# The last expert layer's bias: from a three-row matmul in TensorE's accumulation to an addition on VectorE

## The chip, the cores and the metric

The kernel runs on one core of a Trainium2 chip. The metric is the device time of one execution in microseconds, as the median of several runs. The profile is that of one execution; its times are counted from the first instruction.

## What is computed

The reference takes x of 4 x 512 rows with 256 channels, normalizes the rows to xn, and returns x + attention(xn) + experts(xn). The attention is a differential one (16 heads, head dimension 8, two score maps for each head, an RMS norm of their difference, a projection). The experts are a mixture of 8, of which each row uses its two with the highest gate weight:

```python
gate_weights = jax.nn.softmax(gate_logits, axis=-1)
topv, topi = jax.lax.top_k(gate_weights, TOPK)          # TOPK = 2
h = gelu(einsum('bsd,ndh->nbsh', x, W1) + b1)           # D = 256, H = 512
h = gelu(einsum('nbsh,nhf->nbsf', h, W2) + b2)
eo = einsum('nbsf,nfd->nbsd', h, W3) + b3
out = einsum('nbsd,bsn->bsd', eo, comb)                 # comb: topv at topi
```

The change is about the term b3: each row of an expert's output gets b3 of that expert, and the whole is then multiplied by the row's gate weight.

## The kernel before, in words

Everything is one program with one instruction stream for each engine, and semaphores between them. It has four stages.

1. Start, to about 96 us: the norm, Q/K projections split in three bf16 parts (GpSimd makes the third part at line 563, in turns with VectorE's line 947), the routing on VectorE, and the stores of these to HBM. GpSimd also splits b3 in three bf16 parts here, with four small operations (lines 567 to 573) between the others. SP stores them as `bias_rows` (line 475), and ScalarE waits for `bias_saved` before its first weight load (line 778).
2. Attention, to about 393 us: 32 units, led by TensorE, ScalarE's exponentials and VectorE's maxima.
3. The projection and the change to the experts, to about 429 us. SP loads W3 and the last of W1 into buffers that the attention has freed (lines 491 and 494), then the three bias parts into three partitions of `vbuf` (line 496), and then writes `sums` in five DMAs as the projection's rows come (lines 501 and 503). VectorE's first two copies of W2 wait for these (`sums_in`, line 1135), since they go to the buffer that is being saved.
4. The experts, 39 tiles of 128 rows of one expert each, in 19 pairs and a last single one (`tile_loop`, line 375). The rows of a tile are gathered by index and its results are added to `sums` by index. A last DMA brings `sums` to the output (line 505).

In stage 4 each engine runs its own order, written out by hand:

- TensorE (`experts`, line 1364): for pair i it transposes the next pair's first tile (line 1325), does layer 2 of tile (i, 0), transposes the next pair's second tile, does layer 2 of (i, 1), then layer 1 of the next pair's first tile and layer 3 of (i, 0), then layer 1 of the next second tile and layer 3 of (i, 1). Layers 1 and 2 are line 1332; layer 3 is line 1353 (the bias) and line 1355. Matmuls are fp32, but the bias matmul is bf16: a block of ones of three partitions times the three parts of the expert's bias gives the same bias in each of the 128 rows.
- ScalarE: the two activations (line 840), and `rows_out` (line 847), which takes layer 3's result from PSUM, multiplies it by the rows' gate weights (the scale of the activation) and puts it in `ybuf`. It signals `y_ready`, and may write `ybuf` again once the scatter of two tiles ago has ended (`rows_free`).
- VectorE (`experts`, line 1119): copies the next pair's transposed rows (line 1111) and copies the expert's W1 and W2 to fixed places (line 1117), as the layers before free them.
- GpSimd: for each pair two gathers for the pair after next (`gather`, index copy at line 659, DMA at line 662) and two scatters that add a tile's rows to `sums` (`add_rows`, index copy at line 669, DMA at line 673). It waits for the end of every scatter before the next step, and each scatter waits for `y_ready`.

Of the kernel before, what the change touches and what calls it, by code (L numbers as in the profile page):

```python
# [31 lines left out]
P = 128  # L32
# [24 lines left out]
def build(nc, x, Wqkv, Wproj, lq1, lk1, lq2, lk2, W1, b1, W2, b2, W3, b3, Wg, bg, out):  # L57
# [31 lines left out]
    sums = scratch("sums", [N + P, D], F32)  # L89
    bias_rows = scratch("bias_rows", [3, NE, D], BF16)  # L90

    with ExitStack() as ctx:
# [23 lines left out]
        def in_big(n, dtype=F32):  # L116
# [44 lines left out]
        lam_e = in_big(2)  # L161
        bias_in = in_big(D)
        bias_r = in_big(D)
        bias_p = in_big(3 * D, BF16).rearrange("p (c n) -> p c n", c=3)
        minus1 = in_big(2 * T, BF16)
# [38 lines left out]
            "p (r k h e) -> p r k h e", r=2, k=KB, h=4)  # L204
        b3_sb = vbuf[0:3, 0:NE * D // 2].bitcast(BF16)
        assert NE * D // 2 <= v_words + 2 * KB * 4 * 32
        mx = sb("mx", [P, 2, 4, KB], F32)
# [57 lines left out]
        lam_exp = sem("lam_exp")  # L265
        bias_step = sem("bias_step")
        bias_parts = sem("bias_parts")
        bias_saved = sem("bias_saved")
        xn_saved = sem("xn_saved")
# [37 lines left out]
        y_ps = sem("y_ps")  # L307
        y_ready = sem("y_ready")
        added = sem("added")
        rows_free = sem("rows_free")  # L310
# [97 lines left out]

        W_IN = 16 * (3 + 1 + 4 + 3 + 1)
        CONSTS = 17  # L410
# [9 lines left out]
        def _(sp):  # L420
# [51 lines left out]
            for k in range(4):  # L472
                sp.wait_ge(stacked[k], 16 * 3 * B)
            sp.wait_ge(bias_parts, 1)
            sp.dma_start(bias_rows.rearrange("c e n -> e c n"), bias_p[0:NE]).then_inc(bias_saved, 16)

# [13 lines left out]
            for e in range(NE):  # L490
                sp.dma_start(w3v[:, e, :, :], W3[e].rearrange("(k p) n -> p k n", p=P)
                             ).then_inc(w3_in, 16)
                if e >= NE - late_experts:
                    sp.dma_start(w1v[:, e], W1[e].rearrange("(k p) n -> p k n", p=P)).then_inc(w3_in, 16)
            sp.wait_ge(bias_saved, 16)
            sp.dma_start(b3_sb, bias_rows.rearrange("c e n -> c (e n)")).then_inc(b3_in, 16)

# [13 lines left out]
        def _(pool):  # L511
# [44 lines left out]

            bs = Steps(pool, bias_step)
            nb = slice(0, NE)
            n = 0
            for b in range(B):  # L560
                for f in range(4):
                    pool.wait_ge(part1, n + 1)
                    pool.tensor_tensor(parts[:, n % 4, 2, :], rest[:, n % 2, :], parts[:, n % 4, 1, :],
                                       ALU.subtract).then_inc(part2, 1)
                    n += 1
                if b == 0:
                    bs.then_wait(pool.tensor_copy(bias_p[nb, 0, :], bias_in[nb, :]))
                if b == 1:
                    bs.then_wait(pool.tensor_tensor(bias_r[nb, :], bias_in[nb, :], bias_p[nb, 0, :],
                                                    ALU.subtract))  # L570
                if b == 2:
                    bs.then_wait(pool.tensor_copy(bias_p[nb, 1, :], bias_r[nb, :]))
            pool.tensor_tensor(bias_p[nb, 2, :], bias_r[nb, :], bias_p[nb, 1, :], ALU.subtract
                               ).then_inc(bias_parts, 1)


# [89 lines left out]
            def add_rows(i, q):  # L666
# [3 lines left out]
                ix.wait()  # L670
                pool.wait_ge(y_ready, 2 * i + q + 1 + 2)
                pool.sem_inc(pool_on, 1)
# [25 lines left out]
        def _(act):  # L698

            act.dma_start(bgb, bg.rearrange("(o n) -> o n", o=1).broadcast_to([P, NE])).then_inc(w_in, 16)  # L700
            for a, v in enumerate((lq1, lk1, lq2, lk2)):
                act.dma_start(lam_in[:, a, :], v.rearrange("(o n) -> o n", o=1).broadcast_to([P, HD])
                              ).then_inc(w_in, 16)
            act.dma_start(bias_in[0:NE, :], b3).then_inc(w_in, 16)
            for l, v in enumerate((b1, b2)):
# [66 lines left out]
            def load_weights(i, r):  # L772

                if r == 0:
                    act.wait_ge(rt, RT_STEPS)
                    act.wait_ge(slots_ready, 1)
                    act.wait_ge(xn_saved, 16 * 2)
                    act.wait_ge(bias_saved, 16)
                    act.wait_ge(slot_zero, 16)
# [85 lines left out]
        def _(dve):  # L865
# [248 lines left out]
            def copy_w(l, q, e):  # L1114

                w, now, n = ((w1_sb, w1_now[q], KC * H), (w2_sb, w2_now[:, q], HC * H))[l]
                dve.tensor_copy(now, w[:, bass.ds(e * n, n)]).then_inc(w_ready[l], 1)  # L1117

            def experts(i, pair, ahead):
                e = [expert_of(dve, i + 1, q) for q in ahead]  # L1120
                for q in ahead:
                    dve.wait_ge(l_ps[0], 2 * i + q + 1)
                    copy_xT(i + 1, q)
                    copy_w(0, q, e[q])
                for q in ahead:
                    dve.wait_ge(l_ps[1], 2 * i + q + 1)
                    copy_w(1, q, e[q])

            dve.wait_ge(w12_in, 16 * 3 * (UNITS // 4))
            dve.wait_ge(w3_in, 16 * (NE + late_experts))  # L1130
            e = [expert_of(dve, 0, q) for q in range(2)]
            for q in range(2):
                copy_xT(0, q)
                copy_w(0, q, e[q])
            dve.wait_ge(sums_in, 16 * (B + 1))
            for q in range(2):
                copy_w(1, q, e[q])
# [4 lines left out]
        def _(pe):  # L1142
# [175 lines left out]
            pe.wait_ge(w3_in, 16 * (NE + late_experts))  # L1318
            pe.wait_ge(b3_in, 16)
            pe.transpose(bank[7][:, 0:2 * NE * HC], b12[:, :], ident[0:2 * NE * HC, 0:2 * NE * HC]).then_inc(b12T_ps, 1)  # L1320
# [26 lines left out]
            def layer3(i, q):  # L1347
# [4 lines left out]
                y = bank[6 + q][:, 0:D]  # L1352
                pe.matmul(y, onesb[0:3, :], b3_sb[:, bass.ds(e * D, D)], start=True, stop=False)  # L1353
                for k in range(HC):
                    mm = pe.matmul(y, hT[1][:, q, k, :], w3_sb[:, bass.ds((e * HC + k) * D, D)],  # L1355
                                   start=False, stop=(k == HC - 1))
                mm.then_inc(y_ps, 1)
# [42 lines left out]
```

## Time and profile before

| what | value |
|---|---|
| median of 3 runs | 743.61 us (743.26 to 744.35) |
| span of the profiled execution | 742.2 us (no separate total time is stated for it) |
| TensorE busy, matmuls | 679.7 us, 92% |
| VectorE busy | 408.6 us, 55% |
| ScalarE busy | 348.3 us, 47% |
| GpSimd busy | 347.0 us, 47% |
| mean granted TensorE clock | 0.977 of 2.4 GHz |
| GpSimd, scatter DMA instructions (line 673) | 39, 64.4 us |
| VectorE, weight copies of 128x2048 (line 1117) | 39, 47.6 us |

The busy times are sums over the whole span; they say little about a stage, since each stage has another leader. The span leaves out what lies around the first and the last instruction. A matmul's record includes the way through the array, so that records of matmuls that follow each other overlap; the distance from start to start is what one costs.

### The profile page before, as it was taken

How to read it: one execution, taken by the hardware profiler on the slowest of the kernel's cores; microseconds unless marked ns; L12 is line 12 of the kernel's file. 1: busy time of each engine (PE TensorE's matmuls, PEld its weight loads, DVE VectorE, ACT ScalarE, POOL GpSimd, SP SyncE). 2: the span in 40 equal slices, each digit the busy share in tenths (PEclk: the TensorE clock that was granted, in tenths of full speed). 3: DMA queues.
4: the chain of work that ended last, by engine and by line, in shares of the span. 5: the costliest groups of instructions: out<-in, count | busy, mean ns of one | idle time of the engine just before them, and what ended most of it. 6: DMA issues, size and time to landing. Idle time of an engine off the chain costs nothing.

```text
span 742.2 us, 18185 instructions
## 1 busy us (share of the span) xinstructions
PE 679.7 (92%) x5378; PEld 490.8 (66%) x5411; DVE 408.6 (55%) x874; ACT 348.3 (47%) x830; POOL 347.0 (47%) x554
## 2 busy tenths in 40 slices
PE   0999579999999999999986899999999999999991
PEld 0555345555555555555533799999999999999990
DVE  5676888888888888888847522332223322233210
ACT  0332257766666666666673142333333433334330
POOL 9343045555555555555566324344443444444421
PEclk9999889999999999999998999999999999999997
DMA  5469622313132313232117611212212122121124
GB/s 174 159 220 314 197 80 61 100 58 100 58 100 58 100 58 96 63 88 70 56 41 255 231 28 30 35 28 42 35 29 35 28 42 35 28 35 28 35 24 127
DMA packets 55997, 62.79 MB, mean 85 GB/s; under 512 B 7191, under 2 KB 48247, under 8 KB 55942
## 3 DMA queue, kind: packets, MB, share of 16 engines
q1 hardware_dynamic: 40662, 41.33, 17.5%
q0 software_dynamic: 8704, 10.37, 8.7%
q10 hardware_dynamic: 6608, 10.81, 4.7%
q8 instruction: 11, 0.18, 0.1%
q14 instruction: 12, 0.10, 0.0%
HBM read 39.84 MB, written 24.33 MB: 86 GB/s over the span
## 4 chain that ended last, share of the span: by engine, by line
PE 84%; DVE 7%; DMA 3%; issue 2%; ACT 2%; SPq 1%; POOL 0%; DVEq 0%; ACTq 0%; POOLq 0%
PE bank L1332 28%; PE bank L1224 11%; PE bank L1167 11%; PE bank L1355 10%; PE bank L1211 9%; PE bank L1169 4%; PE bank L1181 3%; PE bank L1234 2%; PE bank L1311 2%; PE bank L1243 1%; DVE mx L911 1%; PE bank L1325 1%; PE bank L1353 1%; DMA sums<-d_all,idx 1%; DVE big L882 1%
## 5 line engine op out<-in xcount | busy, mean ns | idle before, releaser
L911 DVE TENSOR_REDUCE mx<-bank 128x1 f32<-128x384 f32 (+3 forms) x352 | 207.7, 636 | 42.8 <-PE bank L1169 41.3
L805 ACT ACTIVATE shared<-bank 128x512 f32<-128x512 f32 (+1 forms) x352 | 180.2, 553 | 86.0 <-PE bank L1211 48.5
L840 ACT ACTIVATE d_all<-bank,b12T 128x128 f32<-128x128 f32 x312 | 89.1, 369 | 151.0 <-PE bank L1332 151.0
L1332 PE MATMUL bank<-d_all,x_all 128*128 128x128 f32 x1248 | 145.7, 275 | 0.1
L1332 PEld LDWEIGHTS bank<-d_all,x_all 128*128 128x128 f32 x1248 | 142.4, 192 | 0.4 <-ACT d_all L840 0.4
L1167 PE MATMUL bank<-shared,big 125*128 125x384 bf16 (+3 forms) x512 | 129.1, 303 | 9.9 <-DVE mx L911 8.1
L626 POOL TENSOR_SCALAR_AFFINE_SELECT shared<-shared 128x512 f32<-128x512 f32 x128 | 80.8, 639 | 93.7 <-ACT shared L805 92.7
L1111 DVE COPY d_all<-bank 128x256 f32<-128x256 f32 x39 | 16.6, 425 | 174.5 <-PE bank L1325 174.5
L1211 PE MATMUL bank<-big,shared 128*128 128x256 bf16 (+3 forms) x480 | 110.3, 297 | 1.4 <-ACT shared L805 0.9
L1169 PE MATMUL bank<-causal,identb 128*128 128x128 bf16 x512 | 98.7, 221 | 0.0
L1167 PEld LDWEIGHTS bank<-shared,big 125*128 125x128 bf16 x512 | 49.4, 98 | 70.3 <-DVE mx L911 60.5
L1224 PE MATMUL bank<-shared,vbuf 128*32 128x512 f32 (+3 forms) x1024 | 95.1, 444 | 0.8 <-POOL shared L626 0.8
L673 POOL DMA_INDIRECT sums<-d_all,idx x39 | 64.4, 1652 | 45.5 <-ACT d_all L847 24.0
L1355 PE MATMUL bank<-shared,d_all 128*128 x312 | 77.8, 392 | 0.0
L1211 PEld LDWEIGHTS bank<-big,shared 128*128 128x128 bf16 x512 | 45.7, 98 | 40.5 <-ACT shared L805 16.5
L662 POOL DMA_INDIRECT xg<-xn_rows,idx x39 | 50.9, 1304 | 32.6 <-POOL idx L659 31.4
L1117 DVE COPY x_all<-big 128x2048 f32 x39 | 47.6, 1224 | 30.3 <-PE bank L1332 30.0
L1355 PEld LDWEIGHTS bank<-shared,d_all 128*128 128x128 f32 x312 | 56.1, 189 | 10.7
L1169 PEld LDWEIGHTS bank<-causal,identb 128*128 128x128 bf16 x512 | 50.6, 99 | 9.8 <-issue 1.4
L591 POOL DMA_INDIRECT slot_rows<-pair_now,at_now x32 | 31.9, 998 | 25.5 <-POOL pair_now L588 23.8
L1332 PE MATMUL bank<-d_all,outT 128*128 128x128 f32 x320 | 40.2, 280 | 1.5 <-DVE outT L1117 1.5
L1332 PEld LDWEIGHTS bank<-d_all,outT 128*128 128x128 f32 x320 | 38.4, 196 | 1.7 <-DVE d_all L1111 1.7
(161 smaller groups left out, 683.7 us busy)
## 6 DMA issues: line engine op xcount, KB each, us to landing
big<-in_L_ffn_W ACTq DMA_DIRECT2D x16, 512.0 KB, 3.7
big<-q_stack SPq DMA_DIRECT2D x64, 96.0 KB, 2.2
shared<-k_stack SPq DMA_DIRECT2D x64, 96.0 KB, 2.2
shared<-in_L_ffn_W SPq DMA_DIRECT2D x8, 512.0 KB, 8.1
q_stack<-big SPq DMA_DIRECT2D x8, 384.0 KB, 3.1
k_stack<-big SPq DMA_DIRECT2D x8, 384.0 KB, 3.3
x_all<-in_L_attn_x SPq DMA_DIRECT2D x4, 512.0 KB, 9.1
q_stack<-big SPq DMA_DIRECT2D x8, 256.0 KB, 3.2
```

The source lines that it names most:

```text
L626: pool.affine_select(out=diag, in_=diag, compare_op=ALU.is_ge, fill=0.0, base=0, pattern=[[0, 4], [1, P]], channel_multiplier=-1).then_inc ...
L662: pool.indirect_dma_start(out=xg[:, q, :], out_offset=None, in_=xn_rows, in_offset=bass.IndirectOffsetOnAxis(ap=idx[:, q, :], axis=0)).the ...
L673: pool.indirect_dma_start(out=sums, out_offset=bass.IndirectOffsetOnAxis(ap=idx[:, 2, :], axis=0), in_=ybuf[:, q, :], in_offset=None, comp ...
L805: act.activation(pt[kb][:, h0:h0 + heads, :], src, ACT.Exp, scale=SCALE).then_inc(exp_done, 2 if last and n == M_AT - 1 else 1)
L840: ins = act.activation(hT[layer][:, q, c, :], bank[2 * layer + q][:, c * P:(c + 1) * P], ACT.Gelu, bias=b12T[:, bass.ds((layer * NE + e) * ...
L911: dve.tensor_reduce(mx[:, r % 2, h0:h0 + heads, t], src, X, ALU.max).then_inc(s_read, 2 if first and n == O_AT - 1 else 1)
L1167: pe.matmul(o, q_ring[0:MAX_AT, r, h0 + c, t * P:(t + 1) * P], k_ring[0:MAX_AT, r, (h0 + c) % 2, 0:w], start=True, stop=False)
L1169: mm = pe.matmul(o[:, t * P:(t + 1) * P], identb[:, :], causal[:, :], start=False, stop=True)
L1211: mm = pe.matmul(B_BANKS[n % 3][:, c * w:(c + 1) * w], k_ring[:, r, (h0 + c) % 2, kb * P:(kb + 1) * P], q_ring[:, r, h0 + c, kb * P:T], st ...
L1224: mm = pe.matmul(V_BANKS[r % 2][32 * hh:32 * hh + 32, kb * P:T], v_unit[:, r // 2, kb, hh, :], pt[kb][:, hh, :], start=(kb == 0), stop=(kb ...
L1332: mm = pe.matmul(o[:, c * P:(c + 1) * P], w[:, k * H + c * P:k * H + (c + 1) * P], rows[:, k, :], start=(k == 0), stop=(k == chunks - 1))
L1355: mm = pe.matmul(y, hT[1][:, q, k, :], w3_sb[:, bass.ds((e * HC + k) * D, D)], start=False, stop=(k == HC - 1))
```

## The change

The fp32 bias of all experts is held in every partition: SP loads b3 from HBM with a broadcast to 128 partitions, 8 KB in each, into the freed `vbuf`. The preparation of three bf16 parts is gone from GpSimd, with its store and the waits for it, and TensorE no longer waits for the bias. Layer 3 is its four matmuls. ScalarE's `rows_out` is as before and now writes weight times product. VectorE then adds weight times bias to `ybuf` in one `scalar_tensor_tensor` for each tile, at the end of its step for the pair, and signals `y_biased`, for which GpSimd's scatter now waits instead of `y_ready`. VectorE waits for the bias load once, before its first copies of W2. It reads two more expert numbers per pair.

```diff
-        b3_sb = vbuf[0:3, 0:NE * D // 2].bitcast(BF16)
+        b3_all = vbuf[:, 0:NE * D]
...
-            sp.wait_ge(bias_parts, 1)
-            sp.dma_start(bias_rows.rearrange("c e n -> e c n"), bias_p[0:NE]).then_inc(bias_saved, 16)
...
-            sp.wait_ge(bias_saved, 16)
-            sp.dma_start(b3_sb, bias_rows.rearrange("c e n -> c (e n)")).then_inc(b3_in, 16)
+            sp.dma_start(b3_all, b3.rearrange("e n -> (e n)").rearrange("(o n) -> o n", o=1).broadcast_to([P, NE * D])
+                         ).then_inc(b3_in, 16)
...
-                if b == 0:
-                    bs.then_wait(pool.tensor_copy(bias_p[nb, 0, :], bias_in[nb, :]))
-                if b == 1:
-                    bs.then_wait(pool.tensor_tensor(bias_r[nb, :], bias_in[nb, :], bias_p[nb, 0, :],
-                                                    ALU.subtract))
-                if b == 2:
-                    bs.then_wait(pool.tensor_copy(bias_p[nb, 1, :], bias_r[nb, :]))
-            pool.tensor_tensor(bias_p[nb, 2, :], bias_r[nb, :], bias_p[nb, 1, :], ALU.subtract
-                               ).then_inc(bias_parts, 1)
...
-                pool.wait_ge(y_ready, 2 * i + q + 1 + 2)
+                pool.wait_ge(y_biased, 2 * i + q + 1)
...
-            act.dma_start(bias_in[0:NE, :], b3).then_inc(w_in, 16)
...
-                    act.wait_ge(bias_saved, 16)
...
+            def add_bias(i, q, e):
+
+                y = ybuf[:, q, :]
+                dve.wait_ge(y_ready, 2 * i + q + 1 + 2)
+                dve.scalar_tensor_tensor(out=y, in0=b3_all[:, bass.ds(e * D, D)],
+                                         scalar=column(slot_sb, 2 * i + q)[:, 1:2], in1=y,
+                                         op0=ALU.mult, op1=ALU.add).then_inc(y_biased, 1)
+
             def experts(i, pair, ahead):
+                own = [expert_of(dve, i, q) for q in pair]
                 e = [expert_of(dve, i + 1, q) for q in ahead]
...
                     copy_w(1, q, e[q])
+                for q in pair:
+                    add_bias(i, q, own[q])
...
             dve.wait_ge(sums_in, 16 * (B + 1))
+            dve.wait_ge(b3_in, 16)
...
-            pe.wait_ge(b3_in, 16)
...
-                pe.matmul(y, onesb[0:3, :], b3_sb[:, bass.ds(e * D, D)], start=True, stop=False)
                 for k in range(HC):
                     mm = pe.matmul(y, hT[1][:, q, k, :], w3_sb[:, bass.ds((e * HC + k) * D, D)],
-                                   start=False, stop=(k == HC - 1))
+                                   start=(k == 0), stop=(k == HC - 1))
```

## Rows read from the trace of the kernel before

**Rows 1.** The page: the chain that ended last, by line.

```profile
PE bank L1332 28%; PE bank L1224 11%; PE bank L1167 11%; PE bank L1355 10%; PE bank L1211 9%; PE bank L1169 4%; PE bank L1181 3%; PE bank L1234 2%; PE bank L1311 2%; PE bank L1243 1%; DVE mx L911 1%; PE bank L1325 1%; PE bank L1353 1%; DMA sums<-d_all,idx 1%; DVE big L882 1%
```

**Rows 2.** Windows, 480 to 600 us: busy by engine, granted clock, DMA share, GB/s.

```profile
480.00:600.00 120.00, 120.00 (x916) 112.46 (x915) 34.67 (x47) 43.63 (x143) 52.09 (x62) 1.00 0.22 35
```

**Rows 3.** Timeline, TensorE in one pair: start, length, what, xcount.

```profile
563.96 1.95 PE L1332 MATMUL bank<-d_all,dT_b 128*128 128x128 f32 x16
...
565.84 0.28 PE L1353 MATMUL bank<-vbuf,onesb 3*128 x1
...
566.05 1.99 PE L1355 MATMUL bank<-shared,d_all 128*128 x8
...
567.88 0.38 PE L1325 MATMUL bank<-ident,xg 128*128 128x128 f32 x2
...
575.46 1.95 PE L1332 MATMUL bank<-d_all,outT 128*128 128x128 f32 x16
```

**Rows 4.** Timeline, ScalarE and VectorE in the same pair; idle time before.

```profile
562.12 1.14 ACT L840 ACTIVATE d_all<-bank,b12T 128x128 f32<-128x128 f32 x4 [0.62 <-PE bank L1332]
...
564.28 0.47 ACT L847 ACTIVATE d_all<-bank,slot_sb 128x256 f32<-128x256 f32 x1 [1.01 <-PE bank L1355]
...
568.20 0.47 ACT L847 ACTIVATE d_all<-bank,slot_sb 128x256 f32<-128x256 f32 x1 [1.02 <-PE bank L1355]
...
575.79 1.23 DVE L1117 COPY x_all<-big 128x2048 f32 x1 [1.54 <-PE bank L1332]
```

**Rows 5.** Timeline, GpSimd in the same pair, and its gathers as a group.

```profile
565.64 1.64 POOL L673 DMA_INDIRECT sums<-d_all,idx  x1 [0.90 <-ACT d_all L847]
...
570.86 1.58 POOL L673 DMA_INDIRECT sums<-d_all,idx  x1 [0.90 <-POOL idx L669]
...
576.32 1.61 POOL L662 DMA_INDIRECT xg<-xn_rows,idx  x1 [0.83 <-POOL idx L659]
...
581.05 1.62 POOL L673 DMA_INDIRECT sums<-d_all,idx  x1 [0.90 <-ACT d_all L847]
...
L662 POOL DMA_INDIRECT xg<-xn_rows,idx x39: 981/1047/1910, 413.7 to 701.3; - x39
```

**Rows 6.** Groups by line, VectorE's scalar_tensor_tensor: min/median/max ns, first and last start.

```profile
L987 DVE SCALAR_TENSOR_TENSOR big<-big x1: 293/293/293, 83.1 to 83.1; 128x128 f32<-128x128 f32 x1
...
L1050 DVE SCALAR_TENSOR_TENSOR a<-bank,neglam,rsum x17: 483/484/486, 100.3 to 395.8; 128x256 f32<-128x256 f32 x17
```

**Rows 7.** Timeline, one of the late pairs.

```profile
687.67 0.47 ACT L847 ACTIVATE d_all<-bank,slot_sb 128x256 f32<-128x256 f32 x1 [1.01 <-PE bank L1355]
...
690.26 1.64 POOL L673 DMA_INDIRECT sums<-d_all,idx  x1 [0.90 <-POOL idx L669]
...
695.41 2.32 POOL L673 DMA_INDIRECT sums<-d_all,idx  x1 [0.90 <-POOL idx L669]
...
696.42 1.23 DVE L1117 COPY x_all<-big 128x2048 f32 x1
```

**Rows 8.** Line 662, the gathers' time from issue to landing.

```profile
DMA to landing us min/median/max: 2.7/2.8/3.7
```

**Rows 9.** Line 1088, a VectorE operation beside one of GpSimd's.

```profile
L1088 DVE TENSOR_TENSOR rms<-rinv x4: 224/360/1094, 393.8 to 404.4; 128x64 f32<-128x64 f32 x4
```

**Rows 10.** Timeline, the last three tiles: row-out of tile 36, scatters of 36 and 37.

```profile
718.18 0.47 ACT L847 ACTIVATE d_all<-bank,slot_sb 128x256 f32<-128x256 f32 x1 [0.89 <-PE bank L1355]
...
719.43 1.56 POOL L673 DMA_INDIRECT sums<-d_all,idx  x1 [5.66 <-ACT d_all L847]
...
724.49 1.56 POOL L673 DMA_INDIRECT sums<-d_all,idx  x1 [0.89 <-POOL idx L669]
```

**Rows 11.** Windows and timeline where the experts begin.

```profile
417.00:421.00 4.00, 3.56 (x17) 2.78 (x15) 2.09 (x5) 0.00 (x0) 0.00 (x0) 1.00 0.52 165
...
424.46 2.36 DVE L1117 COPY x_all<-big 128x2048 f32 x2 [0.26 <-DMA sums<-x_all]
...
429.19 3.65 PEld L1332 LDWEIGHTS bank<-d_all,x_all 128*128 128x128 f32 x32 [0.36 <-ACT d_all L840]
```

More of the change, by code:

```diff
@@ L89, in build @@
     sums = scratch("sums", [N + P, D], F32)
-    bias_rows = scratch("bias_rows", [3, NE, D], BF16)
     with ExitStack() as ctx:
@@ L161, in build @@
         lam_e = in_big(2)
-        bias_in = in_big(D)
-        bias_r = in_big(D)
-        bias_p = in_big(3 * D, BF16).rearrange("p (c n) -> p c n", c=3)
         minus1 = in_big(2 * T, BF16)
@@ L204, in build @@
             "p (r k h e) -> p r k h e", r=2, k=KB, h=4)
-        b3_sb = vbuf[0:3, 0:NE * D // 2].bitcast(BF16)
-        assert NE * D // 2 <= v_words + 2 * KB * 4 * 32
+        b3_all = vbuf[:, 0:NE * D]
+        assert NE * D <= v_words + 2 * KB * 4 * 32
         mx = sb("mx", [P, 2, 4, KB], F32)
@@ L265, in build @@
         lam_exp = sem("lam_exp")
-        bias_step = sem("bias_step")
-        bias_parts = sem("bias_parts")
-        bias_saved = sem("bias_saved")
         xn_saved = sem("xn_saved")
@@ L308, in build @@
         y_ready = sem("y_ready")
+        y_biased = sem("y_biased")
         added = sem("added")
@@ L407, in column @@
             return v[:, bass.ds(j, 1)].rearrange(f"p o y {' '.join(names)} -> p (o y) {' '.join(names)}")
-        W_IN = 16 * (3 + 1 + 4 + 3 + 1)
+        W_IN = 16 * (3 + 1 + 4 + 2 + 1)
         CONSTS = 17
@@ L554, in _ @@
             pool.wait_ge(w_in, W_IN)
-            bs = Steps(pool, bias_step)
-            nb = slice(0, NE)
             n = 0
```

## The prediction

> **What bounds the kernel now.** I read the chain of waits by line first. Its largest share is line 1332, layers 1 and 2 of the experts [rows 1]; the rest of the expert part's chain is line 1355, layer 3. The windows then say how full TensorE is there: from 480 to 600 us it is busy for 120.00 of 120.00 us, with a granted clock of 1.00, its 2.4 GHz level [rows 2]. So whatever leaves TensorE's queue in the loop shortens the loop, unless something hidden becomes the bound. The timeline of one pair shows what would leave: the bias matmul of line 1353 starts at 565.84 and the first matmul of line 1355 at 566.05; there is no gap on either side [rows 3]. The rest of the reading is about the three engines that must keep up with a faster TensorE: ScalarE's row-out and VectorE's weight copies [rows 4], and GpSimd's chain of two gathers and two adding scatters for each pair [rows 5].
>
> The median of the runs is 743.6 us. The profiled execution has a span of 742.2 us; the sum is made against that span, and the 1.4 us between them is carried over unchanged.
>
> **TensorE, the gain.** Each of the 39 tiles loses one matmul. Its record says 0.28 us, but records overlap: the slot is the distance to the next start, 566.05 - 565.84 = 0.21 us [rows 3]. It could be less if the weight load of line 1355 now comes out in the open; line 1332 goes 16 matmuls in 1.88 us (563.96 to 565.84), 0.12 us each, with a weight load before each, so at worst about 0.11 of the 0.21 us stays. I take 0.21 since the 16 before it hide such loads at their own pace. The last three tiles end differently (below): the 37 slots up to tile 36 count, 37 x 0.21 = 7.8 us.
>
> **VectorE, the added link.** `scalar_tensor_tensor` on 128x256 fp32: the same operation with one source in PSUM took 0.484 us, and one of half the length with both in SBUF 0.293 us [rows 6]. The new one lies between; I take 0.45 plus 0.05 us for one more hop, 0.5 us. In the loop that lies beside TensorE. What is queued behind its two waits is the next pair's copying. The second tile's rows are out at 568.20 + 0.47 = 568.67, where VectorE now already copies xT. After the change the bias follows (to 569.2), then the reads of expert numbers (four instead of two per pair; the trace has no row of them, between nothing and 2.4 us together by the 0.62 us of idle time that ScalarE's row at 562.12 leaves for one such read), then xT and the first weight copy, 1.1 us: done between 570.3 and 572.7. Layer 1 needs that at 575.46 [rows 3, 4]. Cover of 2.8 us is left, so this costs nothing. ScalarE's reuse of the row buffer waits for the scatter before; that one comes one pair earlier, and 0.5 us vanishes in it.
>
> **GpSimd, the near-bound.** Its scatters at 565.64 and 581.05 both came 0.9 us after a row-out, so their distance is TensorE's period, 15.42 us [rows 4, 5]. But it waited hardly at all: the same 0.90 us of idle time stands before the scatter of 570.86, which waited only for GpSimd's own index copy. Its own chain is nearly as long as the period. Part of it is not its own: the first gather lasts 1.61 us, beginning at 576.32 inside VectorE's copy of 575.79 to 577.02, and later ones outside such a copy 1.05 us. Without this stretch the chain is 15.41 - 0.56 = 14.85 us. TensorE's new period is 15.42 - 2 x 0.21 = 15.00 us. GpSimd keeps up by 0.15 us, if nothing new stretches it. Late pairs show what happens when it lags: the scatter of 695.41 took 2.32 instead of 1.6 us and ended at 697.73, right after VectorE's copy of 696.42 to 697.65 [rows 7]. Its next steps then count from the end of a copy, which TensorE paces: it locks to TensorE, with a lag from row-out to scatter of 690.26 - 688.14 = 2.12 us instead of 0.89. In the changed kernel the same lock puts the end of the second scatter 697.73 - 688.14 - 0.21 = 9.4 us after the row-out; from there to the next pair's scatter it is 581.05 - (570.86 + 1.58) - 0.56 = 8.05 us; less the period of 15.0 the lag is 2.4 us. Does such a lag reach TensorE? The gather at 576.32 lands 2.8 us (at most 3.7) later, at 579.1 to 580.0 [rows 8]; its transposes come one period after 567.88, at 583.3 [rows 3]. Of that 3.3 to 4.2 us the three slots that vanish in between take 0.6 and the lag 1.5; 1.2 to 2.1 us are left. So it costs nothing in the likeliest case.
>
> VectorE's new operation can also meet GpSimd. Plain arithmetic of the two gets in each other's way: a 128x64 `tensor_tensor` of line 1088 took 1.09 us at its longest, beside GpSimd's part of the same stage, and 0.22 alone [rows 9]. Whether it also holds up a scatter or gather no row shows; that is rival 1.
>
> The Trainium skill, page "SBUF — State Buffer", section "Who interferes with whom", has it as a rule that a VectorE instruction with two SBUF inputs contends with a GpSimd instruction that reads SBUF. By that rule, with line 1088 the trace agrees.
>
> **The tail.** GpSimd's last three scatters follow each other serially. The first, tile 36, waited for the row-out at 718.18 + 0.47 and started at 719.43 [rows 10]; the rest hangs on it. So the end moves by TensorE's 7.8 us forward and one added link of 0.5 us back. Tile 37's scatter came 5.1 us later, held by the one before it and not by its rows; 38's likewise.
>
> **Loading the bias.** 1.05 MB go to 128 partitions in place of 12 KB, on SP's queue behind the weights and ahead of the five writes of `sums`. From 417 to 421 us the DMA engines move 165 GB/s at a share of 0.52, so 317 GB/s full: 3.3 us of traffic, of which the idle share takes up 1.9 in this window alone. VectorE's first layer-2 copy waited 0.26 us for `sums` at 424.46 and took 1.2; TensorE needs it at 429.19, where it waited for ScalarE [rows 11]. Even 3.3 us late fits into the 3.5. Cost nothing; if reading one row 128 times is half as fast, 3 us more delay, mostly absorbed, at worst 3. The start: GpSimd's four small bias operations sit between its waits for VectorE, SP's store and ScalarE's `bias_saved` wait end before any unit needs them. Nothing.
>
> **Sum.** 742.2 - 7.8 + 0.5 = 734.9 us of span; median 743.6 - 7.3 = 736.3 us.
>
> **Rivals.**
> (1) Slower: GpSimd becomes the bound. If both bias additions of a pair, 0.45 us each, hold up its scatter or gather, its period is 14.85 + 0.90 = 15.75 us. The lag grows by 0.75 a pair, uses up its room (about 2.6 us from a first lag of 1.4) in four pairs, and then TensorE waits ahead of line 1325 in the other 13 of GpSimd's 17 loop passes: 13 x 0.75 = 9.8 us back. 736.3 + 9.8 = 746.1 us. It decides at a GpSimd period of 15.56 us (7.3 / 13 above 15.00). For it: the 0.15 us of room. Against: the two additions start right after row-outs, when GpSimd mostly waits for a landing, and the lock above.
> (2) The same in part: 15.3 us a pair. Room for eight pairs, then 9 x 0.3 = 2.7 us back: 739.0 us.
> (3) The slot is not worth its length, line 1355's weight load comes out: 37 x 0.10 = 3.7 - 0.5, 740.4 us. Against: line 1332 hides them.
> (4) The bias load delays the first layer 2 by up to 3 us: 739.3 us.
> (5) The change does more: with a slot of 0.23 us (0.02 of the wait for a weight load going too) and a link of 0.3 us, 37 x 0.23 - 0.3 = 8.2 us, 735.4 us.
>
> **How the numbers follow.** Forecast 0.68; (1) 0.05; (2) 0.10; (3) 0.08; (4) 0.04; (5) 0.05. Predicted 736.3 us. The range takes in the forecast's own bounds (link 0.3 to 0.7, slot 0.20 to 0.22, runs 0.5 apart) and reaches over (5), (2) and (4) and to the edge of (3): 734.8 to 740.3. A measurement of this kernel tells about 0.2% (1.5 us) from no change; only (1), and an extreme of (2) to (4), falls short of that gain: faster 0.90, same 0.06, slower 0.04.
>
> **What would show it.** Line 1353 gone, line 1355 starting 0.12 us after the last of line 1332; a period of 15.00 us between row-outs; no idle time of TensorE ahead of line 1325; VectorE's new operation 0.42 to 0.48 us and ending at once after row-out; GpSimd's scatter up to 2.5 us after row-out without growing further; scatter 36 near 712.2. Wrong: TensorE waiting for a gather (then 1 or 2), slots of 0.2 us left before line 1355 (3), a wait for `sums` or the bias past 427 us (4).

## The result: slower, 752.1 us

The changed kernel is 1.2% slower. It takes 752.1 us (751.49 to 752.17, 4 runs) against 743.4 us for the kernel before on the same chip: a ratio of 1.0119 [1.0105, 1.0133]. Forecast were 736.3 us and a range to 740.3. The profiled execution took 752.17 us, with a span of 750.4 us; 742.2 us was the span before.

The page of the changed kernel: busy time by engine, the chain by line, and two groups by line.

```profile
PE 666.9 (89%) x5339; PEld 483.5 (64%) x5372; DVE 430.4 (57%) x913; ACT 348.7 (46%) x830; POOL 357.4 (48%) x550
...
DMA sums<-d_all,idx 20%; PE bank L1215 11%; PE bank L1158 11%; PE bank L1202 9%; POOL xg L643 4%; PE bank L1172 4%; PE bank L1160 4%; PE bank L1322 3%; PE bank L1225 2%; POOL idx L650 2%; PE bank L1185 2%; PE bank L1302 2%; PE bank L1234 1%; POOL idx L640 1%; DVE big L861 1%
...
L1102 DVE SCALAR_TENSOR_TENSOR d_all<-vbuf,slot_sb,d_all 128x256 f32<-128x256 f32 x39 | 18.9, 485 | 119.7 <-ACT d_all L826 119.7
...
L650 POOL COPY idx<-token_i 128x1 int32 (+1 forms) x39 | 17.9, 459 | 51.0 <-DMA sums<-d_all,idx 50.8
```

Before, layers 1 and 2 led the chain with 28% and the scatters' landing had 1% [rows 1]. Now the landing has 20% and layers 1 and 2 (now line 1322) have 3%. TensorE is busy for 12.8 us less, and the kernel is slower. The other lines that moved: layer 3 is line 1344, the transposes 1315, row-out 826, the gather 643 with its index copy 640, the scatter 654 with its index copy 650, the copies of xT and weights 1090 and 1096.

Windows, 500 to 600 us of the changed kernel: PE, PEld, DVE, ACT and POOL busy, granted clock, DMA share, GB/s.

```profile
500.00:600.00 100.00, 90.54 (x712) 85.95 (x711) 34.39 (x49) 33.61 (x109) 46.80 (x49) 1.00 0.19 31
```

TensorE was full [rows 2]; now 9.5 of 100 us are empty, at the same granted clock of 1.00. The waits of the changed kernel between 430 and 735 us say for what: us in total, times, longest.

```profile
DVE d_all L1090 <- issue: 38.1, 14, 2.8
POOL sums L654 <- POOL idx L650: 32.0, 36, 1.0
PEld bank L1315 <- DMA xg<-xn_rows,idx: 26.6, 15, 2.0
...
PE bank L1315 <- DMA xg<-xn_rows,idx: 20.8, 14, 1.6
POOL sums L654 <- DVE d_all L1102: 9.8, 2, 6.1
```

The transposes wait for the gathers' landing, 14 times for some 1.5 us. Only 2 scatters waited for the new addition.

The period, from row-out to row-out of the pairs' first tiles, was 15.42 or 15.43 us before in each of 17 pairs. Now it is 14.61, 14.61, 14.62, and then 16.1 to 16.5 (mean 16.38) for 13 pairs; the last three are 14.61, 15.29 and 8.73, 1.2 us below those before. So the books: the first row-out comes 1.1 us earlier, three fast pairs give 2.4 us, thirteen slow ones take 12.4, the last three give 1.2. That is 7.7 us later at the last row-out of these, and 8.2 us at the end of the span. (The first row-out falls anywhere from 438.8 to 441.3 us in the 14 kernels here, so the 1.1 us are not put down to the change.)

**How it begins.** The timeline of the changed kernel where the first slow pair starts: start, length, what, and idle time before.

```profile
473.20 1.63 POOL L654 DMA_INDIRECT sums<-d_all,idx  x1 [0.89 <-POOL idx L650]
...
478.42 1.23 DVE L1096 COPY x_all<-big 128x2048 f32 x1
...
478.50 3.20 POOL L654 DMA_INDIRECT sums<-d_all,idx  x1 [0.89 <-POOL idx L650]
...
480.12 1.50 DVE L1096 COPY x_all<-big 128x2048 f32 x1 [0.48 <-PE bank L1322]
...
488.59 0.44 PE L1315 MATMUL bank<-ident,xg 128*128 128x128 f32 x2 [1.60 <-DMA xg<-xn_rows,idx]
```

The second scatter of the pair takes 3.20 us instead of 1.6. It began 0.08 us after VectorE's copy of a weight and ended at 481.70, 0.08 us after the end of the next such copy (480.12 + 1.50). It is not the only step that was stretched: the second scatter of the pair before took 2.69 us. The lag from a pair's first row-out to its scatter grew from 1.6 to 2.3, 3.7 and 5.8 us. The gathers come late with it, and at 488.59 TensorE waits for one for the first time.

**How it stays.** One later pair, the same view.

```profile
569.96 1.00 POOL L643 DMA_INDIRECT xg<-xn_rows,idx  x1 [0.83 <-POOL idx L640]
...
570.70 0.44 PE L1315 MATMUL bank<-ident,xg 128*128 128x128 f32 x2 [1.55 <-DMA xg<-xn_rows,idx]
...
572.05 1.64 POOL L654 DMA_INDIRECT sums<-d_all,idx  x1 [0.89 <-POOL idx L650]
...
575.91 1.22 DVE L1096 COPY x_all<-big 128x2048 f32 x1
576.04 1.13 POOL L650 COPY idx<-token_i 128x1 int32 x1 [2.36 <-DMA sums<-d_all,idx]
578.06 2.19 POOL L654 DMA_INDIRECT sums<-d_all,idx  x1 [0.89 <-POOL idx L650]
...
578.66 1.50 DVE L1096 COPY x_all<-big 128x2048 f32 x1 [1.54 <-PE bank L1322]
...
583.00 0.43 POOL L640 COPY idx<-token_i 128x1 int32 x1 [2.76 <-DMA sums<-d_all,idx]
...
587.09 0.44 PE L1315 MATMUL bank<-ident,xg 128*128 128x128 f32 x2 [1.56 <-DMA xg<-xn_rows,idx]
...
588.43 1.62 POOL L654 DMA_INDIRECT sums<-d_all,idx  x1 [0.90 <-POOL idx L650]
...
589.70 0.43 DVE L1090 COPY d_all<-bank 128x256 f32<-128x256 f32 x1 [2.79 <-issue]
```

Read it as a circle. The scatter of 572.05 lands, and GpSimd's next index copy starts at 576.04, inside VectorE's copy of 575.91 to 577.13. It takes 1.13 instead of 0.19 us and ends at 577.17. The scatter behind it meets the second copy and takes 2.19 instead of 1.6; an index copy takes 0.43 instead of 0.18 beside an addition. Together 0.94 + 0.6 + 0.25 = 1.8 us. GpSimd's chain with nothing in its way is 14.61 us long in the pair shown under e3, so a pair takes 16.4: 588.43 - 572.05 = 16.38. Why it repeats is read from this timeline: since TensorE now starts each pair when a gather lands, its layers, and with them VectorE's copies, come at fixed distances behind GpSimd's own steps. So the copies fall on the same steps in the next pair.

**What TensorE gained.** The timeline of TensorE, changed kernel:

```profile
578.34 1.95 PE L1322 MATMUL bank<-d_all,outT 128*128 128x128 f32 x16
580.13 1.89 PE L1344 MATMUL bank<-shared,d_all 128*128 x8
581.86 1.95 PE L1322 MATMUL bank<-d_all,dT_b 128*128 128x128 f32 x16
```

Layer 1 and layer 3 of a tile now take 581.86 - 578.34 = 3.52 us from start to start. Before they took 3.92 (a like row at 560.04, to 563.96). That is 0.40 us for each tile and not the slot of 0.21: the 16 matmuls ahead went from 1.88 [rows 3] to 1.79 us, the 8 behind from 567.88 - 566.05 = 1.83 [rows 3] to 1.73. Twice 0.40 makes TensorE's own period 15.42 - 0.81 = 14.61 us.

**The end.** The timeline of tile 36 in the changed kernel:

```profile
726.48 0.47 ACT L826 ACTIVATE d_all<-bank,slot_sb 128x256 f32<-128x256 f32 x1 [0.49 <-PE bank L1344]
...
727.11 0.49 DVE L1102 SCALAR_TENSOR_TENSOR d_all<-vbuf,slot_sb,d_all 128x256 f32<-128x256 f32 x1 [6.36 <-ACT d_all L826]
...
728.36 1.56 POOL L654 DMA_INDIRECT sums<-d_all,idx  x1 [3.73 <-DVE d_all L1102]
```

The added link is 727.60 - 726.95 = 0.65 us, of which 0.16 is the hop.

### The profile page after: what moved, and what is told of

Its sections match the earlier page's. It is cut to its first block, busy times and chain, and to the rows that moved or that the text cites. A ratio compares the mean times of both kernels' runs of the same rounds, so it can differ in the third digit from the quotient of the medians.

```text
span 750.4 us, 18336 instructions
## 1 busy us (share of the span) xinstructions
PE 666.9 (89%) x5339; PEld 483.5 (64%) x5372; DVE 430.4 (57%) x913; ACT 348.7 (46%) x830; POOL 357.4 (48%) x550
## 4 chain that ended last, share of the span: by engine, by line
PE 50%; DMA 21%; issue 9%; POOL 8%; DVE 6%; POOLq 2%; ACT 1%; DVEq 0%; ACTq 0%
DMA sums<-d_all,idx 20%; PE bank L1215 11%; PE bank L1158 11%; PE bank L1202 9%; POOL xg L643 4%; PE bank L1172 4%; PE bank L1160 4%; PE bank L1322 3%; PE bank L1225 2%; POOL idx L650 2%; PE bank L1185 2%; PE bank L1302 2%; PE bank L1234 1%; POOL idx L640 1%; DVE big L861 1%
## 5 line engine op out<-in xcount | busy, mean ns | idle before, releaser
L654 POOL DMA_INDIRECT sums<-d_all,idx x39 | 74.4, 1907 | 42.7 <-POOL idx L650 32.9
L1102 DVE SCALAR_TENSOR_TENSOR d_all<-vbuf,slot_sb,d_all 128x256 f32<-128x256 f32 x39 | 18.9, 485 | 119.7 <-ACT d_all L826 119.7
L1344 PE MATMUL bank<-shared,d_all 128*128 x312 | 73.7, 380 | 1.4 <-ACT d_all L819 1.4
L1202 PEld LDWEIGHTS bank<-big,shared 128*128 128x128 bf16 x512 | 45.7, 98 | 40.6 <-ACT shared L784 16.5
L1096 DVE COPY x_all<-big 128x2048 f32 x39 | 50.9, 1307 | 24.2 <-PE bank L1322 23.9
L643 POOL DMA_INDIRECT xg<-xn_rows,idx x39 | 41.8, 1072 | 32.8 <-POOL idx L640 31.5
L1090 DVE COPY d_all<-bank 128x256 f32<-128x256 f32 x39 | 16.5, 424 | 64.0 <-issue 38.1
L650 POOL COPY idx<-token_i 128x1 int32 (+1 forms) x39 | 17.9, 459 | 51.0 <-DMA sums<-d_all,idx 50.8
```

What stands on the lines that cost most here:

```text
L643: pool.indirect_dma_start(out=xg[:, q, :], out_offset=None, in_=xn_rows, in_offset=bass.IndirectOffsetOnAxis(ap=idx[:, q, :], axis=0)).the ...
L654: pool.indirect_dma_start(out=sums, out_offset=bass.IndirectOffsetOnAxis(ap=idx[:, 2, :], axis=0), in_=ybuf[:, q, :], in_offset=None, comp ...
L1202: mm = pe.matmul(B_BANKS[n % 3][:, c * w:(c + 1) * w], k_ring[:, r, (h0 + c) % 2, kb * P:(kb + 1) * P], q_ring[:, r, h0 + c, kb * P:T], st ...
```

## The experiments

Ratios are to the kernel before on the same chip, whose median was 742.6 to 743.5 us.

**e1: no addition.** The changed kernel without its new link.

```diff
-                pool.wait_ge(y_biased, 2 * i + q + 1)
+                pool.wait_ge(y_ready, 2 * i + q + 1 + 2)
...
-                own = [expert_of(dve, i, q) for q in pair]
...
-                for q in pair:
-                    add_bias(i, q, own[q])
```

> The changed kernel without the bias in layer 3 at all: no matmul, no addition on VectorE, the scatter waits for the row-out again (the output lacks b3). Main theory (GpSimd's serial chain of two gathers and two scatters is the bound, about 14.8 us a pair by itself against TensorE's 14.61, and collisions with VectorE's weight copies add to it): better than the changed kernel but not TensorE's own pace, 14.7 to 15.5 us a pair with TensorE waiting for gathers in later pairs, 731 to 742 us. Rival A (the late VectorE starves TensorE of operands) and rival B (the added link of 0.5 us for each tile is what lengthens GpSimd's chain): both 14.61 us a pair, 728 us.

748.9 us, ratio 1.0071 [1.0048, 1.0095]. All theories missed: removing the matmul, with nothing in its place, already makes the kernel slower. The periods are 14.61 four times, then 16.1 to 16.3. The timeline shows the same two collisions without any addition.

```profile
573.10 1.22 DVE L1096 COPY x_all<-big 128x2048 f32 x1
...
573.45 0.91 POOL L650 COPY idx<-token_i 128x1 int32 x1 [2.54 <-DMA sums<-d_all,idx]
...
575.25 2.19 POOL L654 DMA_INDIRECT sums<-d_all,idx  x1 [0.89 <-POOL idx L650]
...
575.86 1.50 DVE L1096 COPY x_all<-big 128x2048 f32 x1 [1.53 <-PE bank L1319]
...
584.09 0.44 PE L1312 MATMUL bank<-ident,xg 128*128 128x128 f32 x2 [1.36 <-DMA xg<-xn_rows,idx]
```

The additions, their link and their value reads, which are all gone here, account for the rest, 1.0119 - 1.0071 or some 3.5 us.

**e2: no value reads.** The additions stay, but their expert numbers are constants.

```diff
-                own = [expert_of(dve, i, q) for q in pair]
+                own = [0, 0]
```

> The changed kernel, but VectorE reads no expert numbers for the bias: it always adds that of expert 0 (which changes the output), so its next copies start about 1.4 us earlier. Main theory: the collisions move, the period changes, but GpSimd stays the bound: 14.8 to 16 us a pair, 732 to 747 us. Rival A: TensorE is fed in time again, 14.61 us, 728 us. Rival B: nothing changes, the link is still there: 16.4 us, 751 to 753 us.

751.0 us, ratio 1.0104 [1.0078, 1.0129]. The reads are worth about 1 us by the medians, and the intervals of the two kernels overlap. VectorE's 2.8 us between an addition and the next xT copy shrink to 1.45, but the lock comes without them: 14.6 five times, then 16.3 to 16.4. The theory that put the time on the reads is out. The time lies in the range of rival B, the link, and above that of the main theory; e1, which has no link and is slow as well, shows that the link is not what makes the lock.

**e3: copies of two columns.** The additions and the reads stay; VectorE's weight copies in the loop are as good as gone.

```diff
-                dve.tensor_copy(now, w[:, bass.ds(e * n, n)]).then_inc(w_ready[l], 1)
+                m = 2 if part else n
+                dve.tensor_copy(now[:, 0:m], w[:, bass.ds(e * n, m)]).then_inc(w_ready[l], 1)
```

> The changed kernel, but inside the loop VectorE's weight copies copy 2 columns instead of 1024 or 2048, so that tiles after the first use wrong weights (the output differs); reads, waits and the bias addition stay. Main theory: without the copies GpSimd's chain has its own length, 14.7 to 14.9 us a pair, still just above TensorE's 14.61: 731 to 733 us. Rival B: the link stays and so does the period, 16.4 us, 751 to 753 us. Rival A: the 2.8 us of reads ahead of the transposed rows' copy stay, so the period stays above 15.5 us, over 742 us.

729.4 us, ratio 0.9809 [0.9785, 0.9834], somewhat below the main theory's range; 14.61 us in each of 17 pairs, and TensorE waits for no gather. GpSimd's timeline, with nothing stretched:

```profile
560.16 1.63 POOL L654 DMA_INDIRECT sums<-d_all,idx  x1 [0.89 <-POOL idx L650]
564.23 0.18 POOL L650 COPY idx<-token_i 128x1 int32 x1 [2.44 <-DMA sums<-d_all,idx]
565.31 1.58 POOL L654 DMA_INDIRECT sums<-d_all,idx  x1 [0.89 <-POOL idx L650]
569.60 0.18 POOL L640 COPY idx<-token_i 128x1 int32 x1 [2.72 <-DMA sums<-d_all,idx]
...
574.77 1.62 POOL L654 DMA_INDIRECT sums<-d_all,idx  x1 [0.89 <-POOL idx L650]
```

From first scatter to first scatter its own chain takes 14.61 to 15.20 us over 16 pairs, 14.75 on average. It can just not keep up with 14.61, but the lag that this adds up to, 16 x 0.14 = 2.2 us, stays hidden: from row-out to scatter it goes from 1.6 to 3.8 us. With the long copies of VectorE gone the whole gain is there.

**e4: gathers under the scatters, in their old pair.** The gather for the pair after next is issued while a scatter is in flight.

```diff
-                for q in range(2):
-                    gather(i + 2, q)
                 for q in range(2):
-                    add_rows(i, q)
+                    add_rows(i, q, i + 2)
...
+                if ahead is not None:
+                    gather(ahead, q)
                 pool.wait_ge(added, 16 * (2 * i + q) + 16)
```

> The changed kernel with GpSimd's order altered: each gather is issued while the scatter before it is in flight, so its chain is about 4 us shorter for a pair; nothing else. Main theory: TensorE is the bound in every pair at 14.61 us, total 728 to 730 us. Rival A: VectorE is as late as before, 16.4 us, 750 to 753 us. Rival B: as the main theory at most; the link lies beside TensorE too.

838.5 us, ratio 1.1287 [1.1261, 1.1313]: a miss, and my mistake. Each gather now stands behind the scatter's wait for the row-out of its pair, and the next transposes follow that layer 3 at once. The gather was issued at 568.37 and TensorE had waited 4.12 us for it at 571.21, with a period of 20.6 us. Part of that is TensorE's clock: the granted clock from 450 to 800 us is 0.91, and the 32 matmuls of line 1321 behind the wait take 4.88 us where the next 32 take 3.74.

**e6: gathers one pair earlier.** As e4, but three pairs are gathered ahead of the loop.

```diff
-            for i in range(2):
+            for i in range(3):
...
-            with pool.Fori(0, NT // 2 - 2) as i:
+            with pool.Fori(0, NT // 2 - 3) as i:
...
+                    add_rows(i, q, i + 3)
```

> The changed kernel with GpSimd's order altered the other way: each gather is issued one pair earlier than in the changed kernel, in the time in which the scatter before it is in flight, instead of ahead of the two scatters. Main theory (GpSimd's chain with its collisions with VectorE's copies, 16.2 to 16.4 us a pair, is the bound, against TensorE's 14.61): the chain becomes about 4 us shorter, TensorE is the bound in every pair at 14.61 us, total 727 to 731 us. If collisions alone, wherever the copies meet GpSimd, held TensorE, it would stay above 745 us.

728.6 us, ratio 0.9805 [0.9789, 0.9821]: the version that beats both kernels. 14.61 us in each of 17 pairs. VectorE's copies, reads and additions are those of the changed kernel, so it was not VectorE being late that held TensorE there. GpSimd's timeline:

```profile
559.68 1.60 POOL L654 DMA_INDIRECT sums<-d_all,idx  x1 [3.99 <-DVE d_all L1101]
...
567.51 2.59 POOL L643 DMA_INDIRECT xg<-xn_rows,idx  x1 [0.79 <-POOL idx L640]
...
574.29 1.60 POOL L654 DMA_INDIRECT sums<-d_all,idx  x1 [3.99 <-DVE d_all L1101]
```

A gather still takes 2.59 us beside a copy, and nothing follows from it: before each pair's scatter GpSimd has 4 us of idle time and waits for VectorE's addition, which TensorE paces.

**e5: the same order in the kernel before** (the diff of e6).

> The kernel before with the same altered order of gathers. Main theory: TensorE was already the bound there at 15.42 us a pair, so nothing is gained: 741 to 744 us. If GpSimd's chain was part of the bound before, it is faster than 740 us.

743.05 us, ratio 1.0002 [0.9992, 1.0011], period 15.42: the kernel before was bound by TensorE in its loop, as the prediction says.

**e7: the changed kernel with a matmul put back.** Three rows of zeros stand where the bias matmul stood.

```diff
+                pe.matmul(y, zerob[:, 0:P], zerob[:, bass.ds(e + P, D)], start=True, stop=False)
...
-                                   start=(k == 0), stop=(k == HC - 1))
+                                   start=False, stop=(k == HC - 1))
```

> The changed kernel with the addition on VectorE, and in front of the four matmuls of layer 3 again a matmul of the size and type of the removed one, of zeros by zeros, so that TensorE has the work of before. Main theory: TensorE is back at 15.42 us a pair, GpSimd's chain again just keeps up in most pairs, so the kernel with more work is faster than the changed one: 743 to 747 us. If the added operation on VectorE, its wait and its reads were what costs, it stays at 752 us or rises to 755.

743.97 us, ratio 1.0018 [1.0009, 1.0028], period 15.42. With all of its additions the kernel gets 8 us faster by more work on TensorE, since then a gather is never late.

**e10: copies cut in four.**

```diff
-                dve.tensor_copy(now, w[:, bass.ds(e * n, n)]).then_inc(w_ready[l], 1)
+                m = n // 4
+                for c in range(4):
+                    ins = dve.tensor_copy(now[:, c * m:(c + 1) * m], w[:, bass.ds(e * n + c * m, m)])
+                ins.then_inc(w_ready[l], 1)
```

> The changed kernel with each of VectorE's weight copies issued as four copies of a quarter, the same data in all. It asks whether GpSimd is held for the length of one VectorE instruction. If so, a GpSimd step can start between quarters: a step delayed by 1.0 us now waits at most 0.3 us or so for each, VectorE's copies get somewhat longer in total, GpSimd's chain comes to 14.8 to 15.9 us a pair: 732 to 748 us. If GpSimd is held for as long as any copy stands in VectorE's queue, the period stays at 16.4 us or grows with the longer copies: 751 us or more.

744.8 us, ratio 1.002 [0.9999, 1.0041]: 7 us better than the changed kernel, but the pairs take anything from 14.61 to 19.1 us. The longest of them began here:

```profile
539.08 4.34 POOL L654 DMA_INDIRECT sums<-d_all,idx  x1 [0.89 <-POOL idx L650]
...
539.21 2.76 DVE L1098 COPY x_all<-big 128x512 f32 x8
```

Index copies are held for less (their mean is 0.24 us, where the changed kernel has 0.36), but a scatter that meets eight quarters in a row is held through all of them and ends 1.45 us after the last. I had expected a wait of 0.3 us for each step. A cut doesn't bound the hold if the pieces stand back to back.

**What one small matmul costs: e8, e9, e11, e12.** The 0.40 us for each tile needed a price of their own. e8 and e9 are e5 with another bias matmul; e11 and e12 are e6 with a matmul of zeros of 128 rows ahead of layer 3.

e8, two of them:

```diff
                 pe.matmul(y, onesb[0:3, :], b3_sb[:, bass.ds(e * D, D)], start=True, stop=False)
+                pe.matmul(y, onesb[0:3, :], b3_sb[:, bass.ds(e * D, D)], start=False, stop=False)
```

> The kernel before with the altered order of gathers and its bias matmul issued twice in a row (so the bias counts twice and the output differs). It measures what the removed matmul costs in TensorE's queue. If each bf16 matmul costs 0.40 us: 15.6 us more than the same kernel with one, 757 to 760 us. If the 0.40 us are 0.11 to 0.21 us for the matmul and the rest for the two borders between fp32 and bf16 work, which two in a row share: 4 to 8 us more, 746 to 752 us.

e9, one row of fp32:

```diff
-                pe.matmul(y, onesb[0:3, :], b3_sb[:, bass.ds(e * D, D)], start=True, stop=False)
+                pe.matmul(y, onesf[0:1, :], b3_sb[:, bass.ds(e * D, D)], start=True, stop=False)
```

> The kernel before with the altered order of gathers, and the bias matmul in fp32 with one row in place of bf16 with three, in the same place; no addition on VectorE. If the 0.40 us of the removed matmul were two borders between fp32 and bf16 work (0.09 ahead, 0.10 behind) and its own slot of 0.21 us, an fp32 bias matmul costs only its own two passes, 0.21 to 0.25 us for a tile: 37 x 0.23 = 8.5 us more than TensorE without any, 736 to 738 us. If the borders come with any matmul of another shape (few rows, ones), it is 0.40 us or more: 743 to 746 us.

e11 and e12, zeros of 128 rows, in bf16 and in fp32:

```diff
+                pe.matmul(y, zerob[:, 0:P], zerob[:, bass.ds(e, P)].unsqueeze(1).to_broadcast([P, 2, P]),
+                          start=True, stop=False)
```

> The changed kernel with the early gathers, and in front of layer 3's matmuls a bf16 matmul of zeros by zeros, 256 columns as the removed one but with all 128 rows instead of three. TensorE's period without it is 14.61 us a pair, with a three-row one 15.42 (0.40 us for a tile). If what makes the three-row matmul dear is its few rows: about 0.11 us for a tile, 14.83 us a pair, 732 to 734 us. If it is the border between fp32 and bf16 work: 0.40 us for a tile, 15.4 us a pair, 742 to 745 us.

> The same with the matmul of zeros in fp32, two passes as layer 3's own matmuls. The one-row fp32 matmul cost 0.82 us for a tile. If few rows are what is dear: 0.22 to 0.25 us for a tile, 15.05 to 15.11 us a pair, 736 to 739 us. If the place in the stream is dear whatever the rows are: 0.6 us or more, 15.8 us a pair, over 749 us.

| matmul ahead of layer 3, 256 columns | us, ratio | period | cost for each tile |
|---|---|---|---|
| none (e6) | 728.6, 0.9805 | 14.61 | 0 |
| bf16, 3 rows (e5) | 743.1, 1.0002 | 15.42 | 0.40 |
| bf16, 3 rows, twice (e8) | 746.9, 1.0053 [1.0036, 1.007] | 15.64 | 0.40 + 0.11 |
| bf16, 128 rows (e11) | 733.1, 0.9863 [0.9847, 0.988] | 14.83 | 0.11 |
| fp32, 1 row (e9) | 758.2, 1.0198 [1.0178, 1.0219] | 16.25 | 0.82 |
| fp32, 128 rows (e12) | 744.5, 1.0018 [1.0006, 1.0031] | 15.48 | 0.43 |

The cost is half of what the period has above 14.61. TensorE's timeline of e11 and then of e9, the added matmul and layer 3 behind it:

```profile
557.24 0.27 PE L1346 MATMUL bank<-zerob 128*128 x1
557.35 1.89 PE L1348 MATMUL bank<-shared,d_all 128*128 x8
```

```profile
567.34 0.69 PE L1354 MATMUL bank<-vbuf,onesf 1*128 x2
567.96 1.99 PE L1356 MATMUL bank<-shared,d_all 128*128 x8
```

The weight loads tell more. These are the loads beside a bias matmul of the kernel before, whose matmuls are in [rows 3], and then beside the added one of e11.

```profile
565.84 0.09 PEld L1353 LDWEIGHTS bank<-vbuf,onesb 3*128 3x128 bf16 x1
...
566.05 0.30 PEld L1355 LDWEIGHTS bank<-shared,d_all 128*128 128x128 f32 x2
```

```profile
557.13 0.10 PEld L1346 LDWEIGHTS bank<-zerob 128*128 128x128 bf16 x1
557.24 0.52 PEld L1348 LDWEIGHTS bank<-shared,d_all 128*128 128x128 f32 x3
```

With 128 rows each load starts 0.11 us ahead of its matmul, together with the matmul before it. With three rows the load starts only with its own matmul, 0.20 us after the start of the one before, and so does the first load of layer 3 behind it; the same holds for all 32 bias matmuls between 450 and 700 us in this trace. In starts from the last matmul ahead to the second pass of layer 3, that is 0.21, 0.21 and 0.32 us, where e11 has 0.11, 0.11 and 0.22: 0.30 us more, which is the difference between 0.40 and 0.11. In e8 the load of the second bias matmul starts 0.01 us after the first one, so between two matmuls of three rows nothing is late. In e9, all fp32, both loads at the change of row count are late again (0.20 and 0.30 us), and in e12 none is.

With 128 rows the added matmul's slot is its whole price, 0.11 us, and layer 3 takes its usual time. With one or three rows the price is 0.3 to 0.4 us more than that of the same matmul with 128 rows, in bf16 (0.40 against 0.11) and in fp32 (0.82 against 0.43). e8 says that it is paid once for a run of such matmuls, at its borders, and e9 and e11 that the border isn't one between data types: it is where the number of rows changes. e8 and e11 came as the theory of borders and that of few rows expected. The values are not the reason, since e7's three rows of zeros cost what the three rows of bias do; the repeated columns that e11 and e12 stream were not varied by themselves, though the loads that come late are of weights and not of these columns. e9 missed both of its ranges, and e12 fell between the two: I had put an fp32 matmul of 256 columns at about half of what it costs. Layer 3's own four take 1.73 us, which is 0.43 each; I should have read it there.

## Why the prediction was wrong, by its steps

**The step that failed first is the slot of the bias matmul.** The prediction took its distance to the next start, 0.21 us; it is worth 0.40. Nearly half of it lies in the neighbours. The prediction feared that a weight load would come out in the open once the matmul is gone, and took "0.21 since the 16 before it hide such loads". It was the other way round: two loads stood in the open because of the bias matmul, and went under with it. The trace of the kernel before had it: its timeline shows 32 matmuls of line 1332 with no small one behind them.

```profile
568.10 3.74 PE L1332 MATMUL bank<-d_all,x_all 128*128 128x128 f32 x32
571.67 0.38 PE L1325 MATMUL bank<-ident,xg 128*128 128x128 f32 x2
```

That is 3.57 us, or 1.79 for 16, and the 16 ahead of the bias matmul took 1.88 [rows 3]. The 0.09 us between them was there to be seen. The other 0.10 behind it shows in layer 3 itself: its second pass starts 0.32 us after its first (562.13 and 562.45 in the tile before), the later ones 0.22 us apart.

**The second follows from it.** "GpSimd keeps up by 0.15 us" set 14.85 against 15.00. Measured are 14.75 for GpSimd's chain alone (e3) and 14.61 for TensorE. It was mostly TensorE's term that was off, and the order of the two turned. (The pair read for 14.85 had one of the shorter stretched gathers, 1.61 us; most of the loop's take 1.7 to 1.8, which would have given 14.7.)

**The third is the step that cost the time.** "It locks to TensorE" with a lag of 2.4 us and 1.2 to 2.1 us of room: "so it costs nothing". The place was right, the stretch of a scatter to the end of a VectorE copy as well [rows 7], but I counted one stretch, as a step that ends it. The lag grew through three pairs, a gather came too late, and from then on TensorE was paced by GpSimd in place of the other way round. Then two of GpSimd's steps met copies in every pair, and in most pairs a third one met an addition: 16.4 us. A first delay of one late gather, 1.6 us, was paid thirteen times. e1, e3 and e6 show this from three sides: without the additions it stays (748.9), without the copies it goes (729.4), and with the gathers earlier a gather still meets a copy and the loss goes (728.6).

The Trainium skill, page "SBUF — State Buffer", section "Who interferes with whom", says that of a VectorE copy which uses both port pairs and a GpSimd instruction, the one that is first has the shared pair for its whole length, and the other waits until it ends. For the index copy the trace agrees: it began at 576.04, inside the VectorE copy, and ended 0.04 us after it. For the scatters it agrees in part: those of 478.50 and 578.06 ended 0.08 and 0.09 us after VectorE copies that had begun 1.62 and 0.60 us after them, so a scatter already under way is held too, and these copies took 1.50 us instead of 1.23. By that rule the copies, and not the additions, were the thing to count in GpSimd's chain.

**Rival 1, GpSimd as the bound,** named the place, the sign and the count of slow pairs, thirteen, at 0.05; its time, 746.1 us, was 6 us short. Its cause was wrong. It let two additions hold up GpSimd for 0.90 us in a pair; they hold it for about 0.25, and e1 is slower than before without them. Its point of decision, a GpSimd period of 15.56 us, was passed by way of the lock. And the sign that it was to show by, TensorE waiting for a gather, is what the trace shows. Rival 3 (a slot worth 0.10) fell to the other side. Rival 4 (the bias load) did not happen: VectorE's first weight copies in the expert stage waited 0.28 us for `sums`, against 0.26 before [rows 11].

**What held.** TensorE bound the kernel before (e5). The room was about right: the prediction had a lag of 2.4 us and 1.2 to 2.1 more before TensorE waits, and e3's lag went to 3.8 us without a wait. The addition took 0.485 us, where 0.45 was taken. The tail's link was 0.65 us, where 0.5 was taken and 0.3 to 0.7 allowed. From an addition to the next xT copy, where the four value reads stand, it is 2.8 us, above the upper bound of 2.4, and 1.45 us with two reads (e2); what the other two cost in all is about 1 us, not clear of the noise.

## What to carry to other kernels

When a change takes work from the engine that leads, compare its new period with the serial chain of each engine that only just keeps up, and count in that chain every step that may be held by a third engine; a resource 0.1 us short can cost 1.8 us a pair once the leader waits for it. Give the follower slack first, here by issuing the gathers one pair earlier under a scatter in flight, which cost nothing in the old kernel (743.1 us) and turned the change from 752.1 to 728.6 us. And price a small matmul by the whole stretch from one like group to the next, with and without it, and not by its own slot.

## What the runs showed of the hardware

- **Few rows are dear on TensorE.** In a stream of 128-row fp32 matmuls a bf16 matmul of 3 rows costs 0.40 us and one of 128 rows 0.11; in fp32 it is 0.82 for one row and 0.43 for 128. A second one of three rows behind the first adds 0.11. The Trainium skill, page "TensorE: Matmul & The Clock Gate", section "LDWEIGHTS (loading the stationary operand)", says that a weight load with fewer rows takes as long as a full one. The traces agree to within 0.01 us: 0.09 us for 3 rows (before) and 0.10 for 128 (e11) in bf16, 0.18 for one row (e9) and 0.19 for 128 (e12) in fp32. What is dear is not the load's length but its start: where the row count changes, the load starts 0.20 to 0.30 us after the matmul before it instead of with it. What in the engine makes it late no run here tells.
- **A plain copy of 128x1 on GpSimd is held like a DMA issue**, from 0.19 to 1.13 us beside a copy of 128x2048 on VectorE, and from 0.18 to 0.43 beside the addition with its two SBUF inputs.
- **A scatter under way is held by a copy that starts after it**: the scatter of 578.06 took 2.19 us instead of 1.6 and ended 0.09 us after the copy of 578.66, which itself took 1.50 instead of 1.23 us.
- **Short instructions don't protect GpSimd** if they are queued without gaps: 4.34 us instead of 1.6 for one scatter beside eight quarters (e10).
